# Odd tiles of a linear-attention stage reordered on TensorE, and the routing counts moved behind the values product

**Profiler page.** How to read it: one execution, slowest core, us unless ns; L and a number is a source line. 1 busy time by engine, 2 the same in 40 slices (tenths; PEclk the granted TensorE clock), 3 DMA queues, 4 the chain that set the end, 5 groups by cost and what they waited for, 6 DMA issues and landing times. The chain is left out here.

```text
span 873.5 us, 22823 instructions
## 1 busy us (share of the span) xinstructions
PE 796.7 (91%) x8976; PEld 699.3 (80%) x8976; DVE 583.3 (67%) x1399; ACT 385.4 (44%) x892; POOL 358.2 (41%) x367
## 2 busy tenths in 40 slices
PE   5999999999999999999878899999999999999920
PEld 5888888887887878888757799989998999999920
DVE  2567878778787886878867455654565456547945
ACT  3444545445454444545324234543454344433335
POOL 3453174462836537174472743332333223232220
PEclk9999999999999999999999989999999999999965
DMA  9922122232312323121511274542335313427299
GB/s 307 349 76 74 51 83 68 96 104 74 103 49 78 97 89 111 49 83 46 200 49 39 85 174 99 147 98 50 86 75 146 77 19 96 118 24 212 26 269 331
DMA packets 86334, 96.23 MB, mean 110 GB/s; under 512 B 7038, under 2 KB 82084, under 8 KB 86256
## 3 DMA queue, kind: packets, MB, share of 16 engines
q1 hardware_dynamic: 70896, 77.74, 27.3%
q0 software_dynamic: 15360, 17.35, 10.7%
HBM read 51.91 MB, written 52.04 MB: 119 GB/s over the span
## 5 line engine op out<-in xcount | busy, mean ns | idle before, releaser
L565 POOL DMA_INDIRECT sums<-y,to x64 | 112.4, 1756 | 229.1 <-ACT y L713 204.0
L1060 DVE TENSOR_TENSOR s_sb<-bS,cmask 128x1024 f32<-128x1024 f32 x128 | 150.3, 1215 | 12.4 <-PE bS L838 11.0
L492 POOL DMA_INDIRECT slots<-x1g,idx_g x128 | 126.1, 985 | 52.2 <-issue 37.4
L705 ACT ACTIVATE hid<-bS 128x512 f32<-128x512 f32 x128 | 76.1, 598 | 100.0 <-PE bS L775 89.6
L773 PE MATMUL bS<-inT_hi,w_lo 128*128 128x512 f32 x256 | 101.6, 397 | 8.9 <-ACT hid L705 6.7
L775 PE MATMUL bS<-inT_hi,w_hi 128*128 128x512 f32 x256 | 101.2, 395 | 0.0
L774 PE MATMUL bS<-inT_lo,w_hi 128*128 128x512 f32 x256 | 101.1, 395 | 0.0
L1243 DVE TENSOR_TENSOR hid_lo<-hid,hid_hi 128x512 fp32r<-128x512 f32 x128 | 89.0, 696 | 4.4
L1223 DVE TENSOR_TENSOR w_lo<-w_raw,w_hi 128x512 fp32r<-128x512 f32 x52 | 34.6, 690 | 69.4 <-ACT w_hi L695 69.4
L1241 DVE CAST hid_hi<-hid 128x512 fp32r<-128x512 f32 x128 | 57.0, 445 | 35.5 <-ACT hid L705 34.3
L838 PE MATMUL bS<-q_exp,kT 32*128 32x256 f32 x1024 | 74.3, 405 | 3.6 <-ACT kT L612 2.9
(11 more groups left out here) (166 smaller groups left out, 2066.5 us busy)
## 6 DMA issues: line engine op xcount, KB each, us to landing
slots<-rows SPq DMA_DIRECT2D x16, 544.0 KB, 9.3
rows<-slots SPq DMA_DIRECT2D x16, 544.0 KB, 5.3
x_sb<-in_L_attn_X SPq DMA_DIRECT2D x16, 512.0 KB, 4.0
w_raw<-in_L_ffn_wi SPq DMA_DIRECT2D x8, 1024.0 KB, 6.8
w_raw<-in_L_ffn_wo SPq DMA_DIRECT2D x8, 1024.0 KB, 5.9
sums<-x1g SPq DMA_DIRECT2D x16, 512.0 KB, 3.5
xin<-in_L_attn_X SPq DMA_DIRECT2D x15, 512.0 KB, 5.0
x<-sums SPq DMA_DIRECT2D x5, 1024.0 KB, 7.0
```

Of the source, the lines that this page charges most:

```text
L492: pool.indirect_dma_start(slots, bass.IndirectOffsetOnAxis(ap=idx_g[:, j:j + 1], axis=0), x1g[:, half * TPS + t, :], None, bounds_check=la ...
L565: pool.indirect_dma_start(sums, bass.IndirectOffsetOnAxis(ap=to[k % 2][:, j:j + 1], axis=0), y[k % 2][:, j, :], None, compute_op=ALU.add). ...
L705: act.activation(hid[f % 2][:, :], bH[f % 2], ACT.Gelu_apprx_tanh).then_inc(gelu_done, 1)
L1060: dve.tensor_tensor(s_sb[r % 2][:, 2 * half:2 * half + 2, :, :, :].rearrange("p i h j q -> p (i h j) q"), bS[half][:, :, :].rearrange("p i ...
```

**Starting point.**

| Quantity | Value |
|---|---|
| median of 3 (lowest to highest) | 877.26 us (874.51 to 878.57) |
| profiled execution, its span | 875.24 us, 873.5 us |
| busy: PE, DVE, ACT, POOL | 796.7, 583.3, 385.4, 358.2 us |
| 200 to 250 us: PE, DVE, ACT, POOL busy | 48.40, 39.70, 23.53, 27.09 us |
| granted TensorE clock, 200 to 250 us | 1.00 |

**Task.**

```python
Q, K, V = X @ Wq, X @ Wk, X @ Wv              # heads of 16
W = cumsum(einsum('blhd,blhe->blhde', K, V), axis=1)
Y = einsum('blhd,blhde->blhe', Q, W)
x = layernorm(X + Y @ Wo)
probs = softmax(x_grouped @ w_router)         # 8 groups of 1024 tokens, 8 experts, top 2
priority = cumsum(one_hot(top2)) - 1          # place within the expert, 128 at most
h = gelu(expert_in @ wi)                      # per group and expert
x = layernorm(x + combine(h @ wo))
```

**Patch.** In odd slots the values are projected ahead of the keys, the output projection follows, and the keys are transposed only behind it. ScalarE evicts values ahead of keys in those slots. The wait for the bank to be read by the slot search (`cum_read`) moves to just ahead of the keys. In the slots that have them, the counts stand behind the values product of the tile, ahead of the scores, and no longer behind the output projection.

```diff
@@ ScalarE, of_group
                     if left > 2:
-                        k_out(n + 2, (t + 2) % TPS)
+                        if t % 2 == 0:
+                            k_out(n + 2, (t + 2) % TPS)
                         v_out(n + 2, p if t < 2 else 1 - p, (t + 2) % TPS)
+                        if t % 2 == 1:
+                            k_out(n + 2, (t + 2) % TPS)
@@ TensorE, slot
-                if n % TPG == TPS + 1 and n > TPG:
-                    pe.wait_ge(cum_read, n // TPG)
-                new_keys(n + 2)
-                new_values(n + 2)
                 if n % 2 == 0:
+                    new_keys(n + 2)
+                    new_values(n + 2)
                     queries(n + 2)
-            if n + 2 < TILES:
-                turn_keys(n + 2)
+                    turn_keys(n + 2)
+                else:
+                    new_values(n + 2)
+                    if n % TPG == TPS + 1 and n > TPG:
+                        pe.wait_ge(cum_read, n // TPG)
+                    new_keys(n + 2)
                 pe.wait_ge(v_done, n + 3)
...
                 project(n - 1)
-            if n % TPG == TPS and n > TPG:
-                pe.wait_ge(kt_done, n + 3)
-                places(n // TPG - 1)
+            if n % 2 == 1 and n + 2 < TILES:
+                turn_keys(n + 2)
...
                 values(n)
+            if n % TPG == TPS and n > TPG:
+                pe.wait_ge(kt_done, n + 3)
+                places(n // TPG - 1)
```

More of the change, by code:

```diff
@@ L657, in _ @@
         x_hi(1, 1)
+        v_out(1, 0, 1)
         k_out(1, 1)
-        v_out(1, 0, 1)
         kt_out(1)
```

**Forecast.** TensorE was taken to bound the attention stage, busy 48.40 of 50 us. Counts (7.4 us) and odd slots (7 us), together put at 14 us, less 1 us for VectorE, gave 864 us, range 857 to 872 us.

**Effect.** The kernel now needs 1.6% less time.

The changed kernel takes 862.39 us (861.11 to 864.02) beside 876.43 us (874.51 to 878.57) of the kernel before, 14.0 us less; the ratio is 0.984, with a 95% interval of 0.9809 to 0.9872. That is 1.6% less, clear of the noise and inside the range. The profiled execution has a span 13.7 us shorter, with the same number of instructions.

The account below looks back on a forecast made before the run.

Parts of the forecast that it names:

- The counts: Slots with counts, TensorE: the values product fills the 1.16 us wait for transposed keys, 1.05 us each, 7.4 us in all.
- The odd slots: 32 odd slots: values evicted first let the output projection begin at about 202.5, not 202.94; 0.2 to 0.25 us gained each.
- the multiplication by 32: Odd slots, attention stage: a gain of 0.22 us taken for all 32 of them, 7 us.
- The discount: First half of a group: 1 us taken off because VectorE, unbroken through routing and masks, may become what is waited for.
- The fear that later transposed keys hold up the scores: Odd slots: VectorE or later keys delay scores, 32 times 0.3 us slower, 887 us; slower by over 0.5% had chance 0.06.

**Why the prediction was right, and where a step of it missed.**

The main cause: TensorE stood in its own order behind ScalarE's evictions in two places, and the change puts work that is ready in front of each. Each is worth about half, as far as runs that spread over up to 5 us can tell. With the counts moved alone the kernel took 868.6 us (ratio 0.9924), with the odd slots reordered alone 868.07 us (0.9912), with both 862.39 us (0.984), from about 876.5 us. Between 26 us and the scores ahead of the last slot with counts the granted TensorE clock was 1.00 in both traces, and there the changed kernel gained 14.2 us; the two spans differ by 13.7 us. So the clock is not the cause of the gain; it has a part in the loss of the first odd slot, told below.

The counts. The forecast was that the values product fills the wait of 1.16 us for the transposed keys, for 1.05 us in each of seven slots. Right: the slot went from 8.12 to 6.98 us, 1.14 us less, so seven give about 7.9 us where 7.4 us was forecast. The counts begin when they did, as forecast: 6.33 us behind the scores ahead of the slot in both kernels, so VectorE's slot search is not later.

The odd slots. The forecast was 0.2 to 0.25 us each, since the values no longer stand behind the eviction of the keys. The mechanism was right and so was the size in the ordinary slots, 0.25 us in 30 of them. It needs both halves: with only the transposition put behind the projection the kernel took 884.98 us, with only the values taken ahead of the keys 879.58 us. In the first, the projection still starts 2.64 us into the slot; in the second, it starts at 2.77 us behind a transposition that waits for the keys; with both, it starts at 2.18 us.

The step that failed is the multiplication by 32. The first odd slot has no projection to fill the eviction of the keys, and it lost 1.3 us. About 0.5 us of that is the order: with the granted clock at 1.00 throughout, the slot took 3.06 us in a kernel with keys first and 3.54 us in one with values first. The other 0.8 us goes with the clock, which in the changed kernel stood at 0.50 from 20.9 to 23.7 us and in the kernel before only until about 22.3 us. Whether the change has to do with that is open: each kernel has one trace, and two of the other kernels show no low clock there. The last odd slot gained 0.7 us. No input copies occupy ScalarE there, so its projection starts 1.55 us into the slot, 0.70 us earlier than before, of which the late transposition takes back about 0.2 us; another 0.26 us lies between the values product and the scores (1.24 us before, 0.98 us after), and its cause is not shown. Together with 30 times 0.25 us that is 6.9 us beside the 7 us forecast. That the sum came out so near is luck: one slot lost and another gained what was not forecast.

The discount was put in the wrong place as well. The forecast took 1 us off for slots in the first half of a group, where VectorE might become what TensorE waits for. It did not: between 60 and 400 us TensorE's list of waits is empty in the changed kernel, with VectorE busy for 41.40 of 50 us. VectorE gave back 1.1 us in another place, at the end of the stage, where the second last projection waits 2.25 us for it and no longer 1.13 us. It comes with the earlier counts: the same projection waits 1.8 us with the counts moved alone and 1.1 us with the odd slots reordered alone. That earlier work of TensorE reaches the same queue of norm work on VectorE is read from the traces; no run took that queue apart. That the 1 us taken off and the 1.1 us lost are alike is luck as well.

The fear that later transposed keys hold up the scores did not come true: in the slot looked at they leave ScalarE at 200.02 us and the scores start at 200.98 us.

The Trainium skill, in "Perfetto Trace Analysis", section "Identifying the Most-Contended Engine", says that the busy share of matmuls is not a good measure of how close TensorE is to its limit, and to use the share of peak arithmetic and the busy share of weight loads instead. This case agrees: PE was busy for 48.40 of 50 us before, which reads as about 3% of idle time, but the group of eight tiles still became 4.1% shorter (52.42 to 50.26 us); weight loads were busy for 41.23 us of the same window before and 43.00 us after.

**What to carry to other kernels.**

When an engine waits in its own order for another engine's eviction, put something that is already ready into the gap, and bring the eviction that the critical instruction needs to the front of the other engine's queue. Where the filler is ready, as the values product ahead of the counts was, the first move pays by itself (868.6 us here, from 876.58 us). Where TensorE waits for two evictions in a row, as in the odd slots, either move alone may be worth nothing or less (884.98 and 879.58 us) and only both together pay (868.07 us). Count the gain slot by slot at both ends of a pipeline: in the first slots the filler doesn't exist yet, and at the end another engine may be the one that is late.

**What the runs showed of the hardware.**

In these traces, at a granted clock of 1.00, the passes of the projections start 0.12 us apart while each is recorded as 0.28 us long, so a stall of up to 0.16 us shows no idle time at all. In the odd slot before, the last values product started at 202.11 us, the transposition at 202.41 and the projection at 202.94 us, 0.83 us in all, but the idle time shown on PE between these rows is about 0.1 us; in an even slot, where nothing is waited for, the last product ahead, the transposition and the projection start within 0.25 us (209.25, 209.36 and 209.50 us). The starts, and the idle time of the weight loads, tell such a wait; busy time doesn't.

The granted clock at the start of the stage differed from trace to trace. The first odd slot took 3.06 us (keys first) and 3.54 us (values first) from input transposition to scores where it was 1.00; where it stood at 0.50 for a part of the slot, 3.60 us and 4.92 us. In all four traces TensorE had stood idle for about 2 us (1.89 to 2.13 us) ahead of the scores before it, so that idle time alone doesn't tell which level follows.
